# A four-layer graph network: more single-row fetches in two edge layers, 272-column table products, weights loaded earlier, and one moved expansion

## The edit

Three edits. In `edges_rows`, in both layers that use it, 15 tiles for each of the two queues are fetched row by row, where it was 10; the spacing follows from the count: every 12th group for each queue, where it was every 18th. In `nodes_schnet` the products with the table weights and with the attention weights become one product of 272 columns, which VectorE alone takes out of PSUM and which is stored from one buffer with two DMAs; its weights have buffers that exist from the edge phase before on, and are loaded at the end of that phase. In `edges_gat` TensorE's fourth expansion of a step stands ahead of the product for the fall of the maximum and of the fourth window, where it came behind them.

```diff
@@ -565,7 +565,7 @@
     tail(ITERS - 1)
 
 
-def edges_schnet(nc, dram, sh, acc):
+def edges_schnet(nc, dram, sh, acc, nw):
 
     with Phase(nc, "l0") as ph:
...
+                sp.wait_ge(nw_zero, 2)
+                sp.dma_start(nw["w2"][:, :, :], by_half(dram["w2_t"])).then_inc(nw_in, 16)
+                sp.dma_start(nw["w3"][:, :, :], by_half(dram["w3_t"])).then_inc(nw_in, 16)
+                sp.dma_start(nw["wg"][:, :, 0:D], by_half(dram["gat_w_t"])).then_inc(nw_in, 16)
+                sp.dma_start(nw["gw"][:, :, :], by_half(dram["gat_w"])).then_inc(nw_in, 16)
+                sp.dma_start(nw["b2"][:, :], dram["b2"][:, :]).then_inc(nw_in, 16)
+                sp.dma_start(nw["b3"][:, :], on_all(dram["b3"], D)).then_inc(nw_in, 16)
+                sp.dma_start(nw["gat_b"][:, 0:D], on_all(dram["gat_b"], D)).then_inc(nw_in, 16)
+                for h in range(HEADS):
+                    p = (h * HID) % P
+                    for j, name in enumerate(("att_src", "att_dst")):
+                        sp.dma_start(nw["att"][p:p + HID, h * HID // P, j * HEADS + h:j * HEADS + h + 1],
+                                     dram[name][h * HID:(h + 1) * HID].rearrange("(p a) -> p a", a=1)).then_inc(nw_in, 16)
                 sp.wait_ge(pen_out, 32)
+                sp.wait_ge(nw_in, 16 * (7 + 2 * HEADS))
...
+                nc.vector.memset(nw["att"][:, :, :], 0.0).then_inc(nw_zero, 1)
+                nc.vector.memset(nw["gat_b"][:, D:D + 2 * HEADS], 0.0).then_inc(nw_zero, 1)
...
-def nodes_schnet(nc, dram, sh, acc):
+def nodes_schnet(nc, dram, sh, acc, nw):
 
     with Phase(nc, "n1") as ph:
         nm = Norm(ph, sh)
-        w2, w3, wg = (ph.sb(s, [P, KH, D]) for s in ("w2", "w3", "wg"))
-        gw = ph.sb("gw", [P, KH, D])
-        att = ph.sb("att", [P, KH, 2 * HEADS])
-        watt = ph.sb("watt", [P, KH, 2 * HEADS])
-        b2 = ph.sb("b2", [P, KH])
-        b3, gat_b = ph.sb("b3", [P, D]), ph.sb("gat_b", [P, D])
+        w2, w3, wg, gw, att, b2, b3, gat_b = (nw[k] for k in ("w2", "w3", "wg", "gw", "att", "b2", "b3", "gat_b"))
+        DW = D + HEADS
+        DX = D + 2 * HEADS
         ssp = pair_of(ph, "ssp", [P, KH, CN])
-        O = pair_of(ph, "O", [P, CT, D + HEADS])
-        A = pair_of(ph, "A", [P, CT, 2 * HEADS])
+        O = pair_of(ph, "O", [P, CT, DX])
         psO = psum_pair(ph, "psO")
...
-                    hold(pool, ph, a_done, c.n + 3)
                     hold(pool, ph, o_done, c.n + 3)
-                    pool.dma_start(node_rows(dram["tab1"], c.n), O[c.p][:, :, :]).then_inc(o_stored[c.p], 16)
-                    pool.dma_start(node_rows(dram["att_tab"], c.n), A[c.p][:, :, :]).then_inc(a_stored[c.p], 16)
+                    pool.dma_start(node_rows(dram["tab1"], c.n), O[c.p][:, :, 0:DW]).then_inc(o_stored[c.p], 16)
+                    pool.dma_start(node_rows(dram["att_tab"], c.n), O[c.p][:, :, D:DX]).then_inc(o_stored[c.p], 16)
 
                 staggered(pool, step, 0)
-                all_stored(pool, o_stored)
-                all_stored(pool, a_stored)
+                all_stored(pool, o_stored, 32)
...
-                    if at(3):
-                        c = at(3)
-                        act.wait_ge(mm_done, c.n + 3)
-                        wait_stored(act, ph, o_stored, c)
-                        att_ps = nm.psT[c.p][:, 0:CT * 2 * HEADS].rearrange("p (t n) -> p t n", n=2 * HEADS)
-                        nc.scalar.activation(O[c.p][:, :, D:D + HEADS], att_ps[:, :, 0:HEADS], ACT.Copy)
-                        wait_stored(act, ph, a_stored, c)
-                        nc.scalar.activation(A[c.p][:, :, :], att_ps, ACT.Copy).then_inc(a_done, 1)
...
-                staggered(act, step, 3)
+                staggered(act, step, 2)
...
-                nc.vector.tensor_copy(watt[:, :, :].rearrange("p k n -> p (k n)"),
-                                      psO[0][:, 512:512 + KH * 2 * HEADS]).then_inc(watt_done, 1)
+                nc.vector.tensor_copy(wg[:, :, D:DX], psO[0][:, 512:512 + KH * 2 * HEADS].rearrange("p (k n) -> p k n", k=KH)
+                                      ).then_inc(watt_done, 1)
...
                 def table(c):
 
                     dve.wait_ge(mm_done, c.n + 3)
-                    wait_stored(dve, ph, o_stored, c)
-                    for k in range(2):
-                        last = nc.vector.tensor_tensor(O[c.p][:, 2 * k:2 * k + 2, 0:D],
-                                                       psO[c.p][:, k * 512:(k + 1) * 512].rearrange("p (t n) -> p t n", n=D),
-                                                       gat_b[:, :].unsqueeze(1).to_broadcast([P, 2, D]), ALU.add)
+                    wait_stored(dve, ph, o_stored, c, 32)
+                    for k, ps in enumerate((psO[c.p], nm.psT[c.p])):
+                        last = nc.vector.tensor_tensor(O[c.p][:, 2 * k:2 * k + 2, :],
+                                                       ps.rearrange("p (t n) -> p t n", n=512)[:, :, 0:DX],
+                                                       gat_b[:, :].unsqueeze(1).to_broadcast([P, 2, DX]), ALU.add)
                     last.then_inc(o_done, 1)
...
                     if ahead:
                         pe.wait_ge(ssp_done, ahead.n + 1)
                     for t in range(CT):
+                        out = (psO[c.p], nm.psT[c.p])[t // 2][:, t % 2 * 512:t % 2 * 512 + DX]
                         for k in range(KH):
-                            nc.tensor.matmul(nm.psT[c.p][:, t * 2 * HEADS:(t + 1) * 2 * HEADS],
-                                             nm.hT[c.p][:, k, t * P:(t + 1) * P], watt[:, k, :],
-                                             start=(k == 0), stop=(k == KH - 1))
-                    project(nc, psO[c.p], nm.hT[c.p], wg).then_inc(mm_done, 1)
+                            last = nc.tensor.matmul(out, nm.hT[c.p][:, k, t * P:(t + 1) * P], wg[:, k, :],
+                                                    start=(k == 0), stop=(k == KH - 1))
+                    last.then_inc(mm_done, 1)
...
-                        pe.wait_ge(a_done, at(2).n + 1)
+                        pe.wait_ge(o_done, at(2).n + 1)
...
                         edge_maxima(m)
+                    if c:
+                        expand(c, 3)
+                    if m:
                         falls(m)
                     if a:
                         windows(a, 3)
-                    if c:
-                        expand(c, 3)
                     if m:
                         spread(m)
...
     rows_n = min(width, P)
     LAG = deep - 1
-    BY_ROW = 10
+    BY_ROW = 15
     first_at, apart = 20, (GROUPS - 24) // BY_ROW
     by_row = {g: h for h in range(2) for g in range(first_at + h * (apart // 2), first_at + h * (apart // 2) + apart * BY_ROW, apart)}
     turn_of = {g: (h, (g - first_at - h * (apart // 2)) // apart) for g, h in by_row.items()}
```

More of the change, by code:

```diff
@@ L591, in edges_schnet @@
         w_in, cut_sem, setup, bias_mm = S("w_in"), S("cut"), S("setup"), S("bias_mm")
-        pen_out = S("pen_out")
+        pen_out, nw_zero, nw_in = S("pen_out"), S("nw_zero"), S("nw_in")
         edge_in = [S("edge_in0"), S("edge_in1")]
@@ L834, in _ @@
                 skewed(pe, step, tail)
-def nodes_schnet(nc, dram, sh, acc):
+def nodes_schnet(nc, dram, sh, acc, nw):
     with Phase(nc, "n1") as ph:
         nm = Norm(ph, sh)
-        w2, w3, wg = (ph.sb(s, [P, KH, D]) for s in ("w2", "w3", "wg"))
-        gw = ph.sb("gw", [P, KH, D])
-        att = ph.sb("att", [P, KH, 2 * HEADS])
-        watt = ph.sb("watt", [P, KH, 2 * HEADS])
-        b2 = ph.sb("b2", [P, KH])
-        b3, gat_b = ph.sb("b3", [P, D]), ph.sb("gat_b", [P, D])
+        w2, w3, wg, gw, att, b2, b3, gat_b = (nw[k] for k in ("w2", "w3", "wg", "gw", "att", "b2", "b3", "gat_b"))
+        DW = D + HEADS
+        DX = D + 2 * HEADS
         ssp = pair_of(ph, "ssp", [P, KH, CN])
-        O = pair_of(ph, "O", [P, CT, D + HEADS])
-        A = pair_of(ph, "A", [P, CT, 2 * HEADS])
+        O = pair_of(ph, "O", [P, CT, DX])
         psO = psum_pair(ph, "psO")
         S = ph.sem
-        w_in, att_zero, bias_mm, bias_done, watt_mm, watt_done = (S(s) for s in (
-            "w_in", "att_zero", "bias_mm", "bias_done", "watt_mm", "watt_done"))
+        bias_mm, bias_done, watt_mm, watt_done = (S(s) for s in ("bias_mm", "bias_done", "watt_mm", "watt_done"))
         z_done, exp_done, cap_done, ln_done, ssp_done, x_done = (S(s) for s in (
@@ L858, in nodes_schnet @@
         o_stored = [S(f"o_stored{p}") for p in range(2)]
-        a_stored = [S(f"a_stored{p}") for p in range(2)]
         y_added = S("y_added", 2)
@@ L863, in nodes_schnet @@
         o_done = S("o_done", 2)
-        a_done = S("a_done", 2)
         ph.begin()
@@ L870, in _ @@
             def _(sp):
[L871 to L884, removed]
                 def step(at):
@@ L941, in step @@
                         nc.scalar.activation(ssp[c.p][:, :, :], ssp[c.p][:, :, :], ACT.Ln, bias=1.0).then_inc(ln_done, 1)
-                staggered(act, step, 3)
```

(15 more changed lines are left out.)

## What the kernel has to compute

```python
edge_index = jnp.stack([src, dst])
h = relu(layernorm(x)); x = x + schnet(h, ...)   # layer 0
h = relu(layernorm(x)); x = x + gat(h, ...)      # layer 1, 8 heads, softmax over the edges of a node
h = relu(layernorm(x)); x = x + mean(h, ...)     # layer 2
h = relu(layernorm(x)); x = x + gcn(h, ...)      # layer 3, two convolutions

# schnet: W = ssp(edge_attr @ fw1.T + fb1) @ fw2.T + fb2, times a cutoff of the edge weight
#   agg = segment_sum((h @ w1.T)[src] * W, dst);  out = ssp(agg @ w2.T + b2) @ w3.T + b3
# gat:    g = h @ W.T;  logits = leaky_relu(a_s[src] + a_d[dst]);  alpha = softmax over dst
#   a_s = sum(g * att_src), a_d = sum(g * att_dst);  out = elu(segment_sum(alpha * g[src], dst) + bias)
# mean:   segment_sum((h @ W + b)[src], dst) / degree
# gcn:    segment_sum(norm * (h @ W1)[src], dst) + b1, batch norm, relu, a second one of 2 columns
```

## Baseline

| what | value |
|---|---|
| median of three runs | 5585.86 us (5583.74 to 5589.93) |
| the profiled execution's own time | 5593.05 us |
| span of its profile | 5591.2 us |
| TensorE busy | 4029.1 us (72%) |
| VectorE busy | 3609.1 us (65%) |
| GpSimd busy | 3371.4 us (60%) |
| ScalarE busy | 2034.1 us (36%) |
| mean granted TensorE clock | 0.807 of full speed |

### Profiler output for the unedited kernel

How to read it: one execution, slowest core, us unless ns; L and a number is a source line. 1 busy time by engine, 2 the same in 40 slices (tenths; PEclk the granted TensorE clock), 3 DMA queues, 4 the chain that set the end, 5 groups by cost and what they waited for, 6 DMA issues and landing times. The chain is left out here.

```text
span 5591.2 us, 102811 instructions
## 1 busy us (share of the span) xinstructions
PE 4029.1 (72%) x23237; PEld 3362.2 (60%) x23237; DVE 3609.1 (65%) x8141; ACT 2034.1 (36%) x3850; POOL 3371.4 (60%) x3468
## 2 busy tenths in 40 slices
PE   5999999999886888888866565556563343343893
PEld 4888888888666888888855555555553333332231
DVE  5999999999656788888875444444453333333673
ACT  3666666666326556565634000000030000000670
POOL 2777777777117777777602777777737777776003
PEclk8999999999997889898977777777875555555896
DMA  6333333333235555555534333333341111111343
GB/s 205 105 103 103 104 103 104 102 105 103 82 102 134 127 126 127 126 127 125 124 107 125 110 110 109 109 109 108 105 138 28 28 28 28 28 27 24 83 115 103
DMA packets 434206, 553.83 MB, mean 99 GB/s; under 512 B 208293, under 2 KB 300121, under 8 KB 433753
## 3 DMA queue, kind: packets, MB, share of 16 engines
q0 software_dynamic: 153360, 378.57, 24.5%
q1 hardware_dynamic: 275234, 168.71, 11.3%
q10 hardware_dynamic: 5160, 1.66, 0.1%
HBM read 496.50 MB, written 58.92 MB: 99 GB/s over the span
## 5 line engine op out<-in xcount | busy, mean ns | idle before, releaser
L1926 POOL DMA_INDIRECT l_rows<-tmp_tab,src_sb x1624 | 1535.1, 945 | 505.8 <-issue 484.3
L2043 PE MATMUL l_psa<-l_sel,l_rows 128*128 128x128 f32 (+1 forms) x4872 | 969.2, 375 | 1031.7 <-DVE l_sel L1938 688.2
L2043 PEld LDWEIGHTS l_psa<-l_sel,l_rows 128*128 128x128 f32 (+1 forms) x4872 | 851.0, 246 | 1149.6 <-DVE l_sel L1938 758.2
L1952 DVE TENSOR_TENSOR acc<-acc,l_psa 128x256 f32 (+1 forms) x1664 | 584.1, 351 | 1189.4 <-PE l_psa L2043 1016.3
L503 POOL DMA_INDIRECT l_rows<-tmp_tab,l_idx x832 | 882.1, 1060 | 376.2 <-issue 252.4
L1166 POOL DMA_INDIRECT l_rows<-tmp_tab,src_sb x832 | 792.4, 952 | 325.3 <-issue 236.8
L801 PE MATMUL l_psw<-l_fw,l_ssp 128*128 128x256 f32 x3328 | 764.2, 383 | 0.0
L801 PEld LDWEIGHTS l_psw<-l_fw,l_ssp 128*128 128x128 f32 x3328 | 616.7, 190 | 154.4 <-issue 77.3
L1486 PE MATMUL l_psa<-l_sel,l_rows 128*128 128x128 f32 x3328 | 603.0, 310 | 56.7 <-DVE acc L1386 54.8
L1486 PEld LDWEIGHTS l_psa<-l_sel,l_rows 128*128 128x128 f32 x3328 | 509.2, 219 | 73.8 <-DVE acc L1386 61.1
L1386 DVE TENSOR_TENSOR acc<-acc,l_psa 128x384 f32 x832 | 460.5, 553 | 103.2 <-DVE acc L1386 9.6
(11 more groups left out here) (326 smaller groups left out, 5981.5 us busy)
## 6 DMA issues: line engine op xcount, KB each, us to landing
l_rows<-tmp_tab,src_sb POOLq DMA_INDIRECT x2456
l_edge<-in_edge_t SPq DMA_DIRECT2D x104, 256.0 KB
l_own<-tmp_tab SPq DMA_DIRECT2D x1280, 1.0 KB
l_own<-tmp_tab ACTq DMA_DIRECT2D x1280, 1.0 KB
l_own<-tmp_tab ACTq DMA_DIRECT2D x1280, 0.2 KB
l_own<-tmp_tab SPq DMA_DIRECT2D x1280, 0.2 KB
tmp_x<-n_X SPq DMA_DIRECT2D x39, 512.0 KB
n_X<-in_x SPq DMA_DIRECT2D x26, 512.0 KB
```

What stands on the lines that cost most here:

```text
L1926: nc.gpsimd.indirect_dma_start(out=rows[g % ROWS][:, t, :], out_offset=None, in_=table[:, :], in_offset=bass.IndirectOffsetOnAxis(ap=sh["s ...
L1952: nc.vector.tensor_tensor(a, a, p, ALU.add).then_inc(added, 1)
L2043: last = nc.tensor.matmul(by_tile(g)[0:n, t, k * P:(k + 1) * P], left[:, f:f + n], sel[b][:, t, :], start=True, stop=True)
```

## Timing with the edit

Slower: a run takes 0.79% more time than it did.

| kernel | median (range), runs | ratio to before, 95% interval |
|---|---|---|
| before | 5586.06 us (5583.74 to 5591.43), 8 | |
| changed | 5630.89 us (5624.57 to 5636.10), 8 | 1.0079 [1.0068, 1.0090] |

The change costs 44.8 us. The profiled execution took 5633.87 us, with a span of 5632.1 us.

A forecast was written before the change was run, and what follows sets the result against it. GpSimd's gathers pace both later edge layers, but late single rows from SyncE would lengthen them: 5586 + 100 (layers) - 12 (weights) - 20 (wider products) - 27 (attention layer) = 5627 us, range 5602 to 5648.

The forecast's parts named there:

- The main cause: Both later edge layers: SyncE's single rows arrive late, 7.6 us further behind each turn; together +100 us.
- The size in layer 2: First later edge layer: fifteenth tile complete near 4021 us, 48 gathers left, GpSimd ends near 4082 instead of 4051: +31 us.
- The size in layer 3: Second later edge layer: SyncE starts only at 4188.6 us, fifteenth tile lands near 5163, GpSimd ends 69 us later.
- The node stage's weight load: Start of the node stage: it no longer waits 15.4 us for its weights, of which about 12 us go.
- The 272-column products: Node stage: narrow products' 1.93 us a chunk go for wider ones, about 1.6 us x 13 = 20 us gained.
- The moved expansion: Attention layer: VectorE's 27.1 us wait for the values product goes as the expansion moves forward; 27 us for the layer.
- The sum: Whole kernel: 5586 + 100 - 12 - 20 - 27 = 5627 us.
- The strongest opposite case: Both later edge layers: single rows keep up, each gains 12.5 us, time 5502 us; faster by over 0.2% given 0.06.

## Looking back

### Why the prediction was right, and which of its terms were off

**The main cause: the queue that fetches single rows fell behind.** In the last two edge layers GpSimd gathers one tile of edges each 1.25 us and sets the pace, and some tiles are instead fetched by SyncE and ScalarE, row by row, 128 DMAs a tile. SyncE needs 65.2 us for such a tile. The change put its tiles 12 groups apart, where they were 18 (70 gathers or 87.5 us); 12 groups are 46 gathers or 57.5 us, so SyncE lost 7.7 us more each turn. TensorE waited 815.7 us for these tiles, where it had waited 10.2 us. The two layers took 104.7 us longer by their gathers, and the change of 10 to 15 tiles a queue alone, in the kernel before, made it 104.7 us slower (5691.7 against 5587.0 us). With ten tiles put back in the changed kernel it took 5525.8 us. With fifteen tiles kept but two rows fetched by each DMA (half the DMAs, the same bytes, some wrong rows) it took 5508.7 us, and TensorE no longer waited for these tiles: the time in which a queue issues a tile's DMAs is the cost, not the number of the tiles or their bytes. With thirteen tiles a queue, 14 groups or 67.5 us apart, it took 5514.9 us. Between 67.5 and 57.5 us a turn lies the point at which a gain becomes a loss, where SyncE's 65 us put it.

**The size in layer 2, forecast +31 us, was +33.6 us.** The forecast let the fifteenth tile land at the end of an unbroken chain of turns, and GpSimd gather 48 more tiles behind it. The trace shows just that. The forecast left out a small term: TensorE first multiplies the group's four tiles, and GpSimd goes on 5.3 us after the last row's issue ended, where 2 us had been allowed. TensorE started 1.27 us after that issue ended, so the landing took no longer. The Trainium skill, "DMA: Bandwidth & Descriptors", section "Anatomy of one DMA — SWDGE (gpsimd) path", puts the fixed part of a DMA on GpSimd's path at about 2.0 us; these one-row loads go by SyncE's queue, another path, and there the trace's 1.27 us counts.

**The size in layer 3, forecast +69 us, was +71.1 us,** for the reason given: SyncE has other loads ahead of the rows there and starts them 50 us after GpSimd's first gather (4157.05 against 4107.0 us), in layer 2 only 9 us after it (2979.93 against 2971.0 us). These 41 us pass to the end almost whole: the layers' losses differ by 37.5 us. That was visible before, since TensorE already waited 10.2 us for a row-fetched tile in layer 3, and for none in layer 2. The forecast's sum has a slip of 2 us here: its own terms put the last tile's landing at 5165 us, not at 5163.

**The node stage's weight load, forecast -12 us, was right.** TensorE's standstill ahead of the stage shrank from 15.4 us, spent on the weights, to 3.2 us. The stage's products with the first node features began 14.3 us earlier, of which 1.7 us are spread: the last products of the edge phase before it began that much sooner, and they did so by 1.4 us in the kernel before with fifteen tiles too. The loads, issued from 1397 to 1408 us, hid under that phase's last 40 us.

**The 272-column products, forecast 1.6 us a chunk and 20 us in all, gave 1.57 us a chunk and 25.0 us.** A steady chunk fell from 13.72 to 12.15 us, as TensorE lost 16 narrow products, 1.93 us in all, and paid 0.4 us for wider ones. The step that was off is the factor: 13 steady chunks were counted, and the chunks that ran longer than that, at the start and at some instruction boundaries, shrank by more. From the first to the last table that VectorE writes, twelve chunks, the stage fell by 22.8 us, 1.9 us a chunk. Which of the longer chunks gave it I did not separate.

**The moved expansion, forecast -27 us for the whole attention layer, gave about -22 us.** VectorE waited 27.1 us in 1000 us of the layer for the product that makes the values; after the move it waited 1.4 us. But part of it came back as other waits (for the logits' product 7.8 us where it was 4.4), and the layer's gathers ended only 21.7 us sooner after they began. The two traces differ by 25.5 us up to layer 2's first gather, yet the other 3.8 us are mostly the one long execution of the kernel before: with fifteen tiles a queue as the only change, which leaves this stretch as it was before, it took 1352.9 us where the kernel before took 1355.9 and the changed kernel 1330.4. The step that was off is that the whole wait turns into time. The move was not run alone, so this rests on the traces and on the gains together, which measured -61.2 us against a forecast of -59 us.

**The sum** was 5586 + 100 - 59 = 5627 us, and the kernel took 5630.9 us. By the medians its three gains together came 2 us larger and its loss 5 us larger (105.1 us between fifteen and ten tiles in the changed kernel). Within the gains the wider products, 5 us more than forecast, and the moved expansion, 5 us less, cancelled: that part of the closeness is luck. The strongest opposite case, that single rows keep up and the kernel takes 5502 us, needed a queue faster than 57.5 us a tile. The run with two rows to a DMA made such a queue, of 39 us a tile, and took 5508.7 us: the case was priced within 7 us, and its condition was false for rows fetched singly.

### What to carry to other kernels

Work moved from the engine that sets the pace to another queue is free only while that queue's time for one piece is below the spacing of the pieces, and the spacing shrinks both with their number and with the work taken away. Compare the two before counting the gain. Look at the queue's pauses: 17 to 26 us of standing still a turn were all the room there was, and spacing shorter by a third (30 us) used it up. Lateness inside the lookahead, the eight groups by which GpSimd may run ahead, is free (with thirteen tiles TensorE's waits of 31.3 us cost nothing). Beyond it the layer ends when the slow queue ends, plus the rest of the gathers.

### What the runs showed of the hardware

- A DMA of one row, with its address from a register, occupies SyncE's queue for 494 ns and ScalarE's for 471 ns (60.3 us for 128), whether the row has 1024 bytes or 256: 63.4 and 63.2 us a tile. GpSimd's one indirect DMA for 128 rows starts every 1.25 us, also for both widths. So the width of a row plays no part in these times. Of SyncE's 494 ns the DMA instruction itself is 225 ns; two register instructions ahead of it take 44 and 29 ns, and the rest lies between the instructions and in the loads of the registers. The Trainium skill, "DMA: Bandwidth & Descriptors", section "Measured (HBM→SBUF, 128 partitions, SWDGE, issued from GpSimd)", calls transfers under 64 KB descriptor-dominated; the trace agrees in that a quarter of the bytes saves nothing.
- Two neighbouring rows in one DMA take 578 ns instead of 494 ns on SyncE's queue, 17% more for twice the rows. I had expected no more than for one.
- Two queues issuing single rows without a pause do not slow GpSimd's gathers: their median is 946 ns in layer 2 with ten, thirteen and fifteen tiles a queue, and the 48 gathers behind the last row, with both queues at rest, start every 1.25 us like those before.
